# Graph attention on eight batches: prologue and first batch reordered, the column-sum product moved, one residual moved to VectorE

## The diff under test

On TensorE the eleven warming products become ten, all ahead of the product for the score vectors; in the first batch the transposes of batch 1 come behind the first two source tiles, and the third source tile ahead of batch 1's products. On ScalarE the first mark of edges comes ahead of the first two copies, and the column-sum's operand (`widen_hsum`) and copy (`drain_sum`) come later. On VectorE the first batch's score maximum and shift come ahead of the normalisation of batch 1. In every batch the product of the column sum moves from the last `fill_wh` to `fill_m`, and its copy behind `exp_shifted`. The residual of batch 6 goes from GpSimd to VectorE.

```diff
@@ -33,7 +33,7 @@
     BANKS = ((0, 3), (3, 6), (6, 8))
     CHUNKS = 4
     FILLS = 5
-    DRAINS = 5
+    DRAINS = 4
     LAST = BATCHES - 1
     STREAMED = TILES - 2
     LAST_STREAMED = HT
@@ -98,7 +98,7 @@
         adj_loaded = sems("adj_loaded", 2 * CHUNKS)
         stats_ready, var_ready, rstd_ready, xn_ready = sem("stats_ready"), sem("var_ready"), sem("rstd_ready"), sem("xn_ready")
         prep_filled, drained, hsum_ready = sem("prep_filled"), sem("drained"), sem("hsum_ready")
-        m_filled, wh_ready = sem("m_filled"), sem("wh_ready")
+        m_filled, wh_ready, sum_drained = sem("m_filled"), sem("wh_ready"), sem("sum_drained")
         sjmax_ready, m_ready = sem("sjmax_ready"), sem("m_ready")
         factors_ready, b_ready = sem("factors_ready"), sem("b_ready")
         g_filled, v_ready = sem("g_filled"), sem("v_ready")
@@ -268,7 +268,7 @@
                     divide(n - 1)
                 if n + 1 < BATCHES:
                     scale_rows(n + 1)
-                if n > 0:
+                if 0 < n < LAST:
                     residual(n - 1)
             for k, i in enumerate(LAST_ORDER):
                 cols = slice(i * D, (i + 1) * D)
@@ -304,11 +304,10 @@
                 done.then_inc(drained if t1 < TILES else wh_ready, 1)
 
             def drain_sum(n):
-                t0, t1 = WH_FILLS[-1]
-                o = (t1 - t0) * UW + 2
+                act.wait_ge(m_ready, n + 1)
                 wait(act, num_copied, len(BANKS) * (n - 1))
-                nc.scalar.activation(tiny_row[:, n % 2, 0:D], prep[(1 + len(WH_FILLS)) % 3][:, o:o + D], ACT.Copy, scale=TINY
-                                     ).then_inc(drained, 1)
+                nc.scalar.activation(tiny_row[:, n % 2, 0:D], prep[2][:, P + 2:P + UW], ACT.Copy, scale=TINY
+                                     ).then_inc(sum_drained, 1)
 
             def exp_factors(n):
                 act.wait_ge(wh_ready, n + 1)
@@ -340,26 +339,25 @@
 
             act.wait_ge(consts_ready, CONSTANTS)
             nc.scalar.activation(rden[:, :], neg_half[:, :], ACT.Exp).then_inc(warmed, 1)
-            drain_hT(0, 0)
             act.wait_ge(adj_head_loaded, 16)
             nc.scalar.activation(edges[:, 0], adj_cols[:, 0, 0], ACT.Relu, scale=LARGE).then_inc(head_marked, 1)
+            drain_hT(0, 0)
             drain_hT(0, 1)
-            drain_wh(0, 0)
+            for i in range(len(WH_FILLS)):
+                drain_wh(0, i)
+            exp_factors(0)
             widen_hsum(0)
-            drain_wh(0, 1)
-            drain_wh(0, 2)
-            exp_factors(0)
-            drain_sum(0)
-            exp_shifted(0)
             act.wait_ge(adj_loaded[0], 16)
             nc.scalar.activation(edges[:, 1], adj_cols[:, 0, 1], ACT.Relu, scale=LARGE).then_inc(edges_ready, 1)
-            prepare(1)
+            exp_shifted(0)
+            drain_sum(0)
             mark_edges(0, 1)
             mark_edges(0, 2)
+            prepare(1)
+            mark_edges(0, 3)
             for i in range(len(WH_FILLS)):
                 drain_wh(1, i)
-            drain_sum(1)
-            mark_edges(0, 3)
+            exp_factors(1)
             for n in range(BATCHES):
                 if n < LAST:
                     mark_edges(n + 1, 0)
@@ -369,12 +367,12 @@
                     if n > 0:
                         for i in range(len(WH_FILLS)):
                             drain_wh(n + 1, i)
-                        drain_sum(n + 1)
-                    exp_factors(n + 1)
+                        exp_factors(n + 1)
                 if n > 0:
                     exp_of_negative_part(n - 1)
                 if n < LAST:
                     exp_shifted(n + 1)
+                    drain_sum(n + 1)
                     mark_edges(n + 1, 2)
                     mark_edges(n + 1, 3)
             for k, i in enumerate(LAST_ORDER):
@@ -490,20 +488,21 @@
             scaled_variance(0, HT, TILES, 2)
             dve.wait_ge(rstd_ready, 1)
             normalise(0, 0)
+            dve.wait_ge(a_product, 1)
+            nc.vector.tensor_copy(u[:, 0:2], acc[0][:, 0:2]).then_inc(u_ready, 1)
             dve.wait_ge(rstd_ready, 2)
             normalise(0, 1)
-            dve.wait_ge(a_product, 1)
-            nc.vector.tensor_copy(u[:, 0:2], acc[0][:, 0:2]).then_inc(u_ready, 1)
             row_statistics(1)
+            score_maxima(0)
+            score_shift(0)
             dve.wait_ge(rstd_ready, 3)
             xn_free(1)
             normalise(1, 0)
-            score_maxima(0)
-            normalise(1, 1)
-            score_shift(0)
             for n in range(BATCHES):
                 edge_weights(n, 0)
                 edge_weights(n, 1)
+                if n == 0:
+                    normalise(1, 1)
                 if n > 0:
                     copy_bank(n - 1, 0)
                 edge_weights(n, 2)
@@ -533,6 +532,10 @@
                     nc.vector.tensor_reduce(smax_all[:, :], smax[:, :], AX.X, ALU.max).then_inc(smax_ready, 1)
                 if n > 0:
                     elu(n - 1)
+                if n == LAST:
+                    dve.wait_ge(elu_ready, LAST)
+                    wait(dve, stored, 16 * (LAST - 1))
+                    nc.vector.tensor_tensor(res[:, :], ey[:, :], xs[:, LAST - 1], ALU.add).then_inc(res_ready, 1)
 
             def average(k, i):
                 dve.wait_ge(last_summed, k + 1)
@@ -554,6 +557,7 @@
             dve.wait_ge(smax_known, 1)
             nc.vector.tensor_scalar(unsafe[:, :], smax_all[:, :], SAFE_SCORE, None, ALU.is_gt).then_inc(unsafe_ready, 1)
             dve.wait_ge(y_ready, LAST)
+            dve.wait_ge(sum_drained, BATCHES)
             for k, i in enumerate(LAST_ORDER):
                 average(k, i)
                 if k > 0:
@@ -607,7 +611,7 @@
         def _(pe):
             def fill_hT(n, half):
                 pe.wait_ge(xn_ready, 2 * n + half + 1)
-                wait(pe, drained, DRAINS * (n - 1) + 4 + half)
+                wait(pe, wh_ready if half else drained, n if half else DRAINS * n)
                 for t in range(HT):
                     last = nc.tensor.transpose(prep[half][:, t * P:(t + 1) * P],
                                                xn[:, (half * HT + t) * D:(half * HT + t + 1) * D], ident[:, :])
@@ -617,20 +621,18 @@
                 t0, t1 = WH_FILLS[i]
                 bank = prep[(2 + i) % 3]
                 if i == 0:
-                    wait(pe, m_ready, n)
+                    wait(pe, sum_drained, n)
                 pe.wait_ge(drained, DRAINS * n + (1 if t1 <= HT else 2))
                 for t in range(t0, t1):
                     last = nc.tensor.matmul(bank[:, (t - t0) * UW:(t - t0 + 1) * UW], hT[:, t * P:(t + 1) * P], u[:, :],
                                             start=True, stop=True)
-                if t1 == TILES:
-                    pe.wait_ge(hsum_ready, n + 1)
-                    last = nc.tensor.matmul(bank[:, (t1 - t0) * UW:(t1 - t0 + 1) * UW], hsum_wide[:, :], u[:, :],
-                                            start=True, stop=True)
                 last.then_inc(prep_filled, 1)
 
             def fill_m(n):
                 pe.wait_ge(sjmax_ready, n + 1)
                 pe.wait_ge(drained, DRAINS * n + 3)
+                pe.wait_ge(hsum_ready, n + 1)
+                nc.tensor.matmul(prep[2][:, P:P + UW], hsum_wide[:, :], u[:, :], start=True, stop=True)
                 nc.tensor.transpose(prep[2][:, 0:P], sjmax[:, 0:1].to_broadcast([P, P]),
                                     ident[:, :]).then_inc(m_filled, 1)
 
@@ -682,10 +684,9 @@
                 last.then_inc(warmed, 1)
 
             pe.wait_ge(ident_ready, 1)
-            warm(5)
+            warm(10)
             pe.wait_ge(w_loaded, 16)
             nc.tensor.matmul(acc[0][:, 0:2], w_rows[:, :], a_cols[:, :], start=True, stop=True).then_inc(a_product, 1)
-            warm(6)
             fill_hT(0, 0)
             fill_hT(0, 1)
             pe.wait_ge(u_ready, 1)
@@ -694,13 +695,19 @@
             fill_m(0)
             fill_g(0)
             for n in range(LAST):
-                fill_hT(n + 1, 0)
-                fill_hT(n + 1, 1)
+                if n > 0:
+                    fill_hT(n + 1, 0)
+                    fill_hT(n + 1, 1)
                 sum_source(n, 0)
                 sum_source(n, 1)
+                if n == 0:
+                    fill_hT(n + 1, 0)
+                    fill_hT(n + 1, 1)
+                    sum_source(n, 2)
                 for i in range(len(WH_FILLS)):
                     fill_wh(n + 1, i)
-                sum_source(n, 2)
+                if n > 0:
+                    sum_source(n, 2)
                 sum_source(n, 3)
                 fill_m(n + 1)
                 sum_source(n, 4)
```

## What the kernel has to compute

```python
h = relu(layernorm(x))
Wh = einsum('bni,oi->bno', h, W)
si, sj = Wh @ a[0, :128], Wh @ a[0, 128:]
e = leaky_relu(si[:, :, None] + sj[:, None, :], negative_slope=0.2)
attention = softmax(where(adj > 0, e, -9e15), axis=-1)
out = x + elu(einsum('bij,bjo->bio', attention, Wh))
```

## The kernel as it stood

| what | value |
| --- | --- |
| time, median of three (lowest to highest) | 169.86 us (169.39 to 170.51) |
| profiled execution: time, span of the trace | 170.28 us, 168.5 us |
| TensorE matmul, busy | 154.3 us (92%) |
| VectorE, busy | 142.3 us (84%) |
| ScalarE, GpSimd, busy | 108.1 us (64%), 63.1 us (37%) |
| VectorE's pass of the ELU over one batch (L483, 128 x 1024) | 7 times, mean 1214 ns |
| chain that ended last, shares | TensorE 71%, VectorE 16%, ScalarE 4%, DMA 2%, issue 2% |

### Profiler output for the unedited kernel

One profiled execution on the slowest core, in us unless ns is written; L12 is line 12 of the kernel. 1 busy time (PEld: TensorE's weight loads), 2 busy tenths in 40 slices (PEclk: granted clock), 3 DMA queues, 4 the chain that ended last, 5 costly groups with the idle time before them and its releaser, 6 DMA issues.

```text
span 168.5 us, 3361 instructions
## 1 busy us (share of the span) xinstructions
PE 154.3 (92%) x1329; PEld 152.0 (90%) x1329; DVE 142.3 (84%) x264; ACT 108.1 (64%) x161; POOL 63.1 (37%) x50
## 2 busy tenths in 40 slices
PE   5688996999999999999999999999999999999920
PEld 5677996999999999999999999999999999899920
DVE  1756499799998999899989999899989538999980
ACT  3066999955965698486875597459748877050560
POOL 2431330405345164608062524525453116143441
PEclk9999999999999999999999999999999999999995
DMA  5999999999972999099925996299503000300321
GB/s 156 372 427 424 426 416 417 417 418 421 417 319 99 356 428 375 12 309 422 428 89 187 383 424 259 109 350 420 247 0 124 4 0 2 124 4 0 140 82 41
DMA packets 8371, 42.33 MB, mean 251 GB/s; under 512 B 928, under 2 KB 2080, under 8 KB 4384
## 3 DMA queue, kind: packets, MB, share of 16 engines
q1 hardware_dynamic: 8352, 42.08, 62.5%
HBM read 37.88 MB, written 4.19 MB: 250 GB/s over the span
## 4 chain that ended last, share of the span: by engine, by line
PE 71%; DVE 16%; ACT 4%; DMA 2%; issue 2%; SPq 0%; POOLq 0%; POOL 0%
PE acc L646 53%; DVE weights L464 7%; PE prep L623 7%; PE g_row L641 4%; PE prep L612 4%; DMA w_all<-in_params 2%; DVE y L543 2%; PE acc L681 2%; ACT hT L288 1%; DVE xn L438 1%; DVE num L539 1%; ACT edges L327 1%; PE prep L627 1%; DVE hT L549 1%; DVE stats L422 1%
## 5 line engine op out<-in xcount | busy, mean ns | idle before, releaser
L646 PE MATMUL acc<-v,weights 128*128 128x129 f32 x1024 | 119.7, 275 | 0.9 <-DVE weights L464 0.5
L646 PEld LDWEIGHTS acc<-v,weights 128*128 128x128 f32 x1024 | 117.0, 192 | 1.7 <-DVE weights L464 0.7
L464 DVE SCALAR_TENSOR_TENSOR weights<-g_row,q_col,edges 128x1024 f32<-128x1024 f32 x64 | 79.4, 1275 | 7.3 <-PE g_row L641 5.0
L327 ACT ACTIVATE edges<-adj_cols 128x2048 bf16<-128x2048 int32 x31 | 58.8, 1906 | 25.5 <-DVE weights L464 25.5
L236 POOL TENSOR_TENSOR v<-wh,b_col 128x1032 f32<-128x1032 f32 (+2 forms) x9 | 15.4, 1720 | 36.9 <-ACT b_col L321 36.9
L231 POOL TENSOR_TENSOR rstd<-var,neg_half 128x8 f32<-128x8 f32 (+1 forms) x9 | 13.5, 1503 | 40.0 <-DVE var L427 40.0
L438 DVE TENSOR_SCALAR xn<-xs,stats,rstd 128x128 f32<-128x128 f32 x64 | 22.8, 418 | 2.1 <-POOL rstd L231 2.1
L248 POOL TENSOR_TENSOR res<-ey,xs 128x1024 f32<-128x1024 f32 x7 | 16.5, 2356 | 12.8 <-DVE ey L483 12.8
L623 PE MATMUL prep<-w_all,hT 128*128 128x130 f32 x128 | 15.9, 276 | 0.5 <-ACT hT L288 0.5
L623 PEld LDWEIGHTS prep<-w_all,hT 128*128 128x128 f32 x128 | 15.0, 191 | 1.1 <-ACT hT L288 0.7
L242 POOL TENSOR_TENSOR y<-num,rden 128x1024 f32<-128x1024 f32 x7 | 13.3, 1897 | 7.0 <-DVE rden L479 7.0
(11 more groups left out here) (46 smaller groups left out, 67.8 us busy)
## 6 DMA issues: line engine op xcount, KB each, us to landing
adj_cols<-in_adj_turned SPq DMA_DIRECT2D x31, 1024.0 KB, 12.6
xs<-in_x SPq DMA_DIRECT2D x7, 512.0 KB, 5.7
out<-res SPq DMA_DIRECT2D x7, 512.0 KB, 3.0
adj_cols<-in_adj_turned SPq DMA_DIRECT2D x2, 512.0 KB, 6.0
xs<-in_x SPq DMA_DIRECT2D x2, 256.0 KB, 2.9
out<-xn SPq DMA_DIRECT2D x8, 64.0 KB, 1.6
w_all<-in_params SPq DMA_DIRECT2D x1, 129.0 KB, 4.1
```

The costliest lines, as they stand in the source:

```text
L327: nc.scalar.activation(edges[:, 2 * c:2 * c + 2], adj_cols[:, slot], ACT.Relu, scale=LARGE).then_inc(edges_ready, 1)
L464: nc.vector.scalar_tensor_tensor(weights[:, jt], g_row[:, :], q_col[:, n % 2, jt:jt + 1], edges[:, jt], ALU.max, ALU.min).then_inc(weighte ...
L646: return nc.tensor.matmul(bank_of(i), weights[:, jt, i * P:(i + 1) * P], v[:, n % 2, jt], start=jt == 0 and i % 3 == 0, stop=jt == TILES - ...
```

## Measured

Run time went up by 0.65%.

The changed kernel takes 171.63 us (median of 20 runs, 170.18 to 175.26) against 170.13 us for the kernel before (20 runs): a ratio of 1.0065, with a 95% interval of 1.0042 to 1.0088. So the kernel is slower by about 1.1 us. The traced execution took 172.56 us, with a span of 170.7 us against 168.5 us; it is one of the slower ones, so its differences are about twice the typical ones.

A forecast was written before the change was run, and what follows sets the result against it. TensorE was taken to bound the kernel from about 28 to 141 us, leaving when it passes batch 1's score maximum and the tail: 169.86 - 0.5 (prologue) - 0.2 (tail) = 169.1 us, range 168.2 to 169.9 us.

The forecast's parts named there:

- The maximum ahead of batch 1's normalisation brings the first weights to about 14.5 us: Prologue: with an earlier first mark and a shorter queue ahead of the transposes, first weights move from 15.92 us.
- VectorE's work from batch 2's statistics to the maximum is unchanged: Prologue: after waiting for batch 2's x, VectorE does the same work as before up to batch 1's score maximum.
- Batch 2's x lands near 21.3 us and eats the lead: Prologue: the load behind 6.4 MB in one queue makes VectorE wait, cutting the 1.4 us lead.
- The load would leave 0.5 us of the lead: Prologue: of the 1.4 us lead, about 0.5 us reaches 28.25 us, the end of TensorE's last idle time.
- The residual on VectorE, 0.2 us net: Tail: the residual adds about 1.2 us on VectorE and gives back 1.4 us through a shorter first `y`.
- The steady stretch is unchanged: From about 28 to 141 us: TensorE without a gap, 18.2 us a batch, with the same products.

The follow-up runs named there:

- the first four experiments: Changed kernel with warming products added (170.14 us), half of batch 1's normalisation moved back (169.83), the first batch's VectorE and TensorE order restored (169.30), or the first two together (170.52).

## Looking back

### Why the prediction was wrong

I had forecast 169.1 us (the sum, 169.86 - 0.5 - 0.2, is nearer to 169.2), a gain of 0.7 us; the kernel became slower, by a ratio of 1.0065 or about 1.1 us.

**The main cause is the new order of the first batch on VectorE and TensorE, above all the four passes of batch 1's normalisation that it puts between the score maximum and the first weights.** With those four passes alone moved ahead of the maximum again the kernel took 169.83 us, 0.9991 of the kernel before (0.9959 to 1.0023), against 1.0065 for the whole change. With the whole order of the first batch put back on VectorE and TensorE, and all the rest of the change kept, it took 169.30 us, 0.9976 of before, so the rest of the change alone costs nothing. Three things work together; the second is in part the doing of the new prologue.

- *The first weights come late.* The maximum also releases GpSimd's scaling, and beside it the four passes took 2.64 us instead of 1.11; the first weights started at 17.31 us, against 15.92 before, although g_row was done at 15.38 us. With the four passes moved back the weights started at 15.13 us; in that trace the clock happened to fall later, so not all of the 2.2 us is the passes' doing. But the kernel was also faster where the clock was low: three of its executions with a mean clock of 0.964 or 0.965 took 170.12 to 170.59 us, beside a kernel before of 169.73 us; those of the changed kernel with 0.969 or less had a median of 171.7 us, beside 170.13 us.
- *TensorE runs at half rate, twice.* In the trace after, the granted clock was 0.5 (1.2 GHz) for most of 9.0 to 12.7 us, and the 16 records of the first batch's products took 3.58 us; with added products that kept the clock at 1.00 they took 1.95 us, and the first weights started at 15.38 us with the four passes still in their place. Before the change six warming products had kept TensorE busy from 6.44 to 9.21 us, ahead of the first transposes; the change took them from there, and no run put back just these. Later TensorE, which used to transpose batch 1 while it waited for the first weights, did nothing for 3.2 us; the clock fell to 0.5 again, and the 32 records of the first two source tiles took 5.48 us instead of 3.84. With the clock kept the kernel took 170.14 us, 1.0029 of before (1.0004 to 1.0055). Of the 15 executions of the changed kernel that the comparison uses, the 8 with a mean clock of 0.974 or more had a median of 170.5 us, the 7 with 0.969 or less one of 171.7 us.
- *TensorE's new order passes the lateness on.* From the first source tile to the fill of batch 1's maximum TensorE has no gap: 5.48 us of source tiles, 0.87 of transposes, then 1.79 each for a source tile, the products and another source tile, 11.7 us in all, and the fill begins at 30.35 us instead of 28.25. Before, TensorE waited 1.43 us at that place. Only the transposes are new work on this path. No run put back TensorE's order alone, but it was kept in the run with the four passes moved back, which lost nothing.

How the loss divides between the passes and the clock can't be read as a sum, since each run that takes one away also moves the other; keeping the clock gave back about half, moving the passes all.

The steps of the prediction in turn:

- *The maximum ahead of batch 1's normalisation brings the first weights to about 14.5 us*: wrong, 17.31 us, and this is the step on which the sum broke. The prediction gave no price to the four passes that now stood behind the maximum, and it took the shorter queue of warming products ahead of the transposes as a gain alone, with TensorE's products behind it at their old rate. It had itself read from the tail that a VectorE pass beside GpSimd's residual took 1.68 us instead of 0.29: the hold-up was seen in one place and not looked for in the other, where the change put the two side by side. How much hangs on this step can be estimated from the rows of the trace after: with weights at 14.5 us, the first source tile 1.3 us behind them (18.63 against 17.31) and then the same slow 11.7 us of TensorE, the fill would have begun at about 27.5 us, within the forecast, which was 0.5 us ahead of 28.25. The Trainium skill, "SBUF — State Buffer", section "SBUF: two separate sides", says that GpSimd and certain VectorE operations lock one pair of ports against each other, whichever starts first for its whole instruction. The trace agrees: one of the four passes took 1.52 us beside a GpSimd instruction of 1.48 us.
- *VectorE's work from batch 2's statistics to the maximum is unchanged*: wrong too, but as a consequence. I followed VectorE alone and did not add up TensorE's new order, whose last products the maximum needs. VectorE's part was the same (statistics at 21.91 us against 21.89), yet the maximum came at 29.26 us instead of 28.04, since it had to wait 1.13 us for the copy of those products. With the four passes moved back the fill began at 28.22 us in spite of TensorE's new order and of source records at half rate.
- *TensorE's clock* was in no step: I took the durations of before, where the granted clock showed no fall until the last slice, for a new order with new gaps. The Trainium skill, "TensorE: Matmul & The Clock Gate", section "HAM oscillation — how this bites in real kernels", says that long gaps put the engine back to half rate. The trace agrees for the second fall: 3.2 us of nothing, then 0.56 on average for 3.8 us. The first fall came behind short pieces of work with gaps of no more than 0.7 us.
- *Batch 2's x lands near 21.3 us and eats the lead*: right as to the landing. In the traces of the four experiments on the changed kernel that kept the load in its old place VectorE waited for it, and its landing let it go at 20.59, 21.20, 21.25 and 21.76 us. In three of the four that wait is on the chain that ended last. With the first weights at 14.24 us VectorE waited 2.32 us for the load. With the load put one place earlier and half of the products added behind g_row taken out, the kernel took 168.26 us, 0.9858 of before; no run tells the two apart, and the load alone gave the kernel before 0.3%.
- *The load would leave 0.5 us of the lead*: not settled. In the kernel before the statistics started at 21.89 us, 0.1 to 1.3 us behind these landings. The runs with the order mended came to 0.9991 and 0.9976, with intervals that hold no gain at all as well as the forecast gain of 0.7 us.
- *The residual on VectorE, 0.2 us net*: right in kind. It took 1.23 us (estimate 1.2), the first `y` 0.29 instead of 1.68, and from the end of the last g_row to the end of that `y` the chain went from 14.8 to 14.7 us.
- *The steady stretch is unchanged*: right. A batch takes 18.2 us before and after (the fill of the maximum at 46.69 and 64.86 us before, the same transpose at 48.73 and 66.89 us after).

One thing stays open. With full clock and early weights together, and the load in its old place, the kernel took 170.52 us (1.0028 to 1.0086 of before), clearly more than with the early weights alone; the trace of its fastest execution, 169.59 us, shows only the wait for the load and a first source tile held back by the added products.

### What to carry to other kernels

When an order is changed, add up every engine's new chain to the join, not only the one that ended last before: work that another engine did in its waiting time comes onto the path when it is moved behind the wait. A lead is worth only what the next bound allows, so look for the next landing in the queue first; here the mended reorder became a gain of 1.4% once a load was moved by one place and half of the filler products behind g_row, which had held back real work, were taken out. And check what each moved wait releases: the maximum, moved ahead, also let GpSimd start, beside the passes that now stood between it and the weights.

### What the hardware showed that I had not expected

A VectorE pass over 128 x 128 elements can take as long as the GpSimd instruction beside it: 1516 ns beside 1480. The four passes (14 to 18 us) and the two scalings (14 to 20 us) in the trace after the change (duration in ns: least, median, most):

```profile
L436 DVE TENSOR_SCALAR xn<-xs,stats,rstd x4: 337/517/1516, 14.7 to 15.9; 128x128 f32<-128x128 f32 x4
...
L236 POOL TENSOR_TENSOR v<-wh,b_col x2: 618/1049/1480, 15.3 to 15.8; 128x258 f32<-128x258 f32 x1, 128x774 f32<-128x774 f32 x1
```

The pass of weights is not held: with the four passes ahead of the maximum and the added products, the weights started at 14.24 us beside the same scaling (14.07 to 16.13 us), and two of them took 2.48 us, against 2.46 after the change, where the scaling was over. Its first operand comes from PSUM, and that of the normalisation from SBUF; no run shows whether that is the reason.

The mean granted clock varied from execution to execution of one kernel, from 0.939 to 0.977 in the changed kernel, where 28 executions of the kernel before, beside the first four experiments, gave 0.983 to 0.994. The times varied with it: 170.18 to 172.56 us in the 15 executions of the comparison, where the kernel before stayed within 169.12 to 170.94 us. With added products that kept the clock (0.985 to 0.993) the changed kernel stayed within 169.30 to 170.80 us. So here gaps in TensorE's work went with spread as well as with time.
